# A four-stage convolution and attention kernel: the last image's end moved into the next stage, constants loaded earlier, moments placed elsewhere, loops written out

## The chip, the cores and the metric

The kernel runs on one core of a Trainium2 chip. The metric is the device time of one execution in microseconds (us), the median of several runs. The core has five engines with an instruction stream each: TensorE (PE, matmuls; PEld is its weight load), VectorE (DVE), ScalarE (ACT), GpSimd (POOL) and SyncE (SP), which here does nothing but issue DMAs. They wait for one another by semaphores only.

## The reference

The input x is 16 images of 64x64 pixels with 96 channels, in float32. Three layers follow one another, each behind a normalisation and with a residual:

```python
# per image, layer 0 (after a group normalisation)
xu = upsample(x)                              # band-limited, by FFT
h = coef0 + coef1 * (xu @ W1.T + b1) + coef2 * (xu @ W1.T + b1)**2
t1 = x + lowpass(h @ W2.T + b2)[::2, ::2]
# layer 1, attention part: 4096 tokens of an image, 96 -> 192 channels
X = fft(relu(bn1(layernorm(t1) @ w1.T)), axis=tokens)
xr = relu(X.real * diag(r) - X.imag * diag(i) + rb)
xi = relu(X.imag * diag(r) + X.real * diag(i) + ib)
t2 = t1 + bn2(real(ifft(xr + 1j * xi)) @ w2.T)
# layer 1, feed-forward part, every product and sum rounded to small floats
out = t2 + q(q(relu(q(layernorm(t2) @ q(W1).T)) @ q(W2).T))
```

The kernel takes the resampling on a 96x96 grid and the Fourier transforms as matrix products.

## The kernel before, in words

The program is four stages, one after another. Each stage is one block: all engines enter it together, and leave it when the slowest has finished its stream, SP with its stores landed. Images are worked on in pairs, 64 rows of each on 64 partitions. Between the stages everything goes through DRAM: t1 (the residual stream), rows, cols. SBUF and PSUM tiles live inside their stage, apart from inv1, inv2 and the two Fourier matrices fwd and back.

**Stage 1, `conv_layer` (tiles c_).** Each image is 24 slices of its upsampled grid. A slice goes up in width (L477), is split into two float32r parts by POOL (L405, L407), widened to 384 channels (L489 to L494), squared (ACT L639, DVE L738), narrowed (L508) and taken down in width (L521, kept in c_u by DVE at L758). SP sends each c_u to DRAM (zt, L307) and brings it back transposed as c_z (L316, one sixth of it at a time). When the last sixth is there, PE takes the rows down (`rows_down`, L532, six pieces), DVE adds the residual in c_res (`residual`, L766), and SP stores c_res to t1 (L297). For all images but the last, this end lies inside the next image's slices. For the last it stands alone behind everything. The twelve images of pairs 1 to 6 run in a hardware loop (`all_images`, `Fori` with three turns of two pairs) on SP, PE, ACT and DVE. POOL has them written out. L457 (`channel_sums`) stands once per pair in PE's stream.

**Stage 2, `attention_rows` (tiles r_).** SP loads one quarter of a pair's t1 as r_t (L889), then seven small constants (L917), then the other seven quarters of the first two pairs, then fwd and back (L923). DVE takes statistics of 8 token columns at a time (`stats`, L1102), POOL makes mean and root of them (L950 to L971), DVE folds the batch norm into the weights (L1143 to L1148, behind a wait for all seven constants) and normalises (L1117); PE transposes (L993), projects (L1005) and transforms along rows (L1020) and SP stores four DMAs per unit (L912) from a ring of four r_seg slots. There are 64 units.

**Stage 3, `attention_columns` (tiles m_).** SP loads the first group of m_a (L1267, four DMAs), then 23 constants (L1293), then the other groups. PE, ACT and DVE wait for all constants before anything.

**Stage 4, `finish` (tiles f_).** SP loads three constants (L1719), the first quarter of cols and t1 (L1690, L1694), four constants (L1722), then the rest; PE and DVE wait for all seven constants. Work goes in 64 steps of 8 token columns, software-pipelined. DVE's step n is: bias and relu of the hidden layer (f_y, L1980), normalise f_xh (L1969), second bias f_z (L2000), cast f_h (L1991), then `stats` (L1935), and in odd steps the small sums of `moments` between them (f_total L1943 to f_var L1955). POOL adds the residual (f_tn, L1754) as soon as f_z is there, and takes the root (f_rstd, L1747) as soon as f_var is there. All engines run the steps 2 to 49 in a hardware loop of three turns; the last sixteen are written out.

## Time and profile before

| | us |
|---|---|
| median of 3 runs (lowest, highest) | 3330.36 (3329.96, 3333.15) |
| the profiled execution: its own time | 3322.83 |
| its span | 3321.0 |
| stage 1, to the last residual of the last image | 0 to 1938.3 |
| stage 2, first load to last store issued | 1942.5 to 2309.6 |
| stage 3, first load to last store issued | 2312.4 to 2815.3 |
| stage 4, first load to the last addition | 2817.8 to 3312.5 |

The mean granted PE clock is 0.971 of full speed. The profiled execution took 7.5 us less than the median of the runs. A timeline row reads: start, duration, engine, line, operation, out<-in with shapes, count, and in brackets how long the engine sat idle before it and what ended that. SPq rows are DMAs being issued, not their transfers. "issue" means that the engine waited for nothing that the profile shows.

### The profile page before, as it was taken

The page shows a single profiled execution, that of the slowest core. Times are in us where ns is not written, and L with a number is a line of the kernel's source. Part 1 is how long each engine was busy: PE and PEld are TensorE (multiplying, and loading weights), DVE is VectorE, ACT ScalarE, POOL GpSimd, SP SyncE. Part 2 cuts the span into 40 slices and gives each one's busy share as a digit, 9 for nine tenths or more (in the row PEclk, how much of TensorE's full clock was granted, in tenths as well). Part 3 has the DMA queues.
Part 4 walks back from the last instruction along what each step waited for, and adds up shares of the span by engine and source line. Part 5 has one row for each costly group of instructions (what it writes and reads, how often), then busy time and mean ns, then how long its engine had stood idle before and what let it go on. Part 6 is the DMA issues. An engine that isn't in the chain of part 4 may idle for free. (4 is left out here: it accounts for less than half of the span.)

```text
span 3321.0 us, 108299 instructions
## 1 busy us (share of the span) xinstructions
PE 3041.6 (92%) x41592; PEld 2440.5 (73%) x41592; DVE 2141.0 (64%) x5527; ACT 1965.8 (59%) x3105; POOL 1221.3 (37%) x1693
## 2 busy tenths in 40 slices
PE   6999999999999999999999959997899998777776
PEld 5888888887888888888888836665788887334443
DVE  3645645545546546556455547775777776899997
ACT  3555555554555555555555426664677775688887
POOL 4524424424434334334233236663000000355555
PEclk9999999999999999999999979998999999999997
DMA  2434544454455255265335567775866662976752
GB/s 87 71 60 97 85 72 90 74 88 90 65 94 106 48 96 102 47 111 87 63 57 84 87 217 225 220 210 145 185 163 161 161 162 83 227 163 156 163 142 67
DMA packets 369593, 390.93 MB, mean 118 GB/s; under 512 B 193606, under 2 KB 333994, under 8 KB 368810
## 3 DMA queue, kind: packets, MB, share of 16 engines
q1 hardware_dynamic: 369066, 383.77, 53.8%
q8 instruction: 347, 5.69, 0.8%
q14 instruction: 180, 1.47, 0.2%
HBM read 220.09 MB, written 163.58 MB: 116 GB/s over the span
## 5 line engine op out<-in xcount | busy, mean ns | idle before, releaser
L738 DVE TENSOR_TENSOR c_s<-c_lin,c_ph 128x384 f32<-128x384 f32 x1152 | 638.5, 554 | 722.3 <-ACT c_lin L639 716.1
L639 ACT ACTIVATE c_lin<-c_ph,c_coef 128x384 f32<-128x384 f32 x1152 | 720.2, 670 | 474.7 <-PE c_ph L494 462.4
L508 PE MATMUL c_pv<-c_w,c_s 128*64 128x96 f32 x13824 | 657.6, 249 | 0.0
L508 PEld LDWEIGHTS c_pv<-c_w,c_s 128*64 128x64 f32 x13824 | 585.5, 137 | 96.5 <-issue 96.4
L405 POOL CAST c_x_hi<-c_xn 96x384 fp32r<-96x384 f32 x384 | 193.2, 503 | 1100.6 <-ACT c_xn L631 1098.5
L631 ACT ACTIVATE c_xn<-c_px,c_shift,c_rstd 96x384 f32<-96x384 f32 x384 | 254.3, 662 | 390.9 <-PE c_px L477 389.9
L489 PE MATMUL c_ph<-c_x_hi,c_w_hi 97*128 97x384 f32 x1152 | 430.7, 374 | 10.3 <-issue 8.8
L407 POOL TENSOR_TENSOR c_x_lo<-c_xn,c_x_hi 96x384 fp32r<-96x384 f32 x384 | 385.8, 1005 | 30.8
L494 PE MATMUL c_ph<-c_x_lo,c_w_hi 97*128 97x384 f32 x1152 | 392.2, 340 | 0.8 <-POOL c_x_lo L407 0.5
L490 PE MATMUL c_ph<-c_x_hi,c_w_lo 97*128 97x384 f32 x1152 | 389.8, 338 | 0.0
L489 PEld LDWEIGHTS c_ph<-c_x_hi,c_w_hi 97*128 97x128 f32 x1152 | 217.1, 188 | 76.2 <-issue 35.2
L1341 PE MATMUL m_px<-fwd,m_a 128*128 128x128 f32 x1584 | 202.1, 279 | 29.4 <-DVE m_rb L1496 25.2
L521 PE MATMUL c_pe<-c_v,c_down_w 128*64 128x192 f32 x2304 | 219.9, 326 | 1.1 <-DVE c_u L758 1.1
L494 PEld LDWEIGHTS c_ph<-c_x_lo,c_w_hi 97*128 97x128 f32 x1152 | 218.0, 189 | 0.8 <-POOL c_x_lo L407 0.8
L490 PEld LDWEIGHTS c_ph<-c_x_hi,c_w_lo 97*128 97x128 f32 x1152 | 218.2, 189 | 0.0
L1341 PEld LDWEIGHTS m_px<-fwd,m_a 128*128 128x128 f32 x1584 | 191.6, 193 | 35.2 <-issue 30.7
L1754 POOL TENSOR_TENSOR f_tn<-f_tn,f_z 128x768 f32<-128x768 f32 x64 | 163.3, 2552 | 141.9 <-DVE f_z L2000 141.9
L747 DVE TENSOR_TENSOR c_v<-c_pv,c_const_v 128x288 f32<-128x288 f32 x384 | 173.8, 453 | 42.5 <-PE c_pv L508 42.5
L1882 ACT ACTIVATE f_y<-f_pm 128x1536 f16<-128x1536 f32 x128 | 185.7, 1451 | 19.4 <-issue 12.2
L1737 POOL MEMSET f_power<- 128x16 f32 x1 | 0.1, 117 | 525.4 <-POOLq L1200 525.4
L1005 PE MATMUL r_ph<-r_w,r_tt 97*128 97x192 f32 x1024 | 189.0, 327 | 0.0
L521 PEld LDWEIGHTS c_pe<-c_v,c_down_w 128*64 128x64 f32 x2304 | 153.8, 137 | 15.7 <-issue 1.3
(143 smaller groups left out, 5168.3 us busy)
## 6 DMA issues: line engine op xcount, KB each, us to landing
rows<-r_seg SPq DMA_DIRECT2D x256, 192.0 KB, 3.1
zt<-c_u SPq DMA_DIRECT2D x384, 96.0 KB, 2.4
c_z<-zt SPq DMA_DIRECT2D x96, 384.0 KB, 6.9
m_a<-rows SPq DMA_DIRECT2D x96, 288.0 KB, 5.4
c_xl<-in_x SPq DMA_DIRECT2D x32, 768.0 KB, 5.2
c_res<-in_x SPq DMA_DIRECT2D x96, 256.0 KB, 4.2
t<-c_res SPq DMA_DIRECT2D x96, 256.0 KB, 3.1
r_t<-t SPq DMA_DIRECT2D x32, 768.0 KB, 5.5
```

The costliest lines, as they stand in the source:

```text
L405: nc.gpsimd.tensor_copy(x_hi[0:C, i % XS, :], xn[0:C, i % 2, :]).then_inc(hi_ready, 1)
L407: nc.gpsimd.tensor_tensor(x_lo[0:C, i % XS, :], xn[0:C, i % 2, :], x_hi[0:C, i % XS, :].bitcast(F32), ALU.subtract).then_inc(lo_ready, 1)
L489: nc.tensor.matmul(out, w1_hi[:, chunk], x_hi[:, i % XS, :], start=True, stop=False)
L490: nc.tensor.matmul(out, w1_lo[:, chunk], x_hi[:, i % XS, :], start=False, stop=False)
L494: nc.tensor.matmul(out, w1_hi[:, chunk], x_lo[:, i % XS, :], start=False, stop=True).then_inc(h_full, 1)
L508: last = nc.tensor.matmul(pv[SIDE * half:SIDE * (half + 1), i % 2, C * j:C * (j + 1)], s[:, i % 2, m, at:at + SIDE], w2[:, m, :], start=(m ...
L521: last = nc.tensor.matmul(pe_[SIDE * (r % 2):SIDE * (r % 2 + 1), to:to + 2 * C], down_w[:, n, :], v[:, at:at + 2, j, :], start=(j == GRID ...
L631: nc.scalar.activation(xn[0:C, i % 2, :], px[0:C, i % 2, 0:BN], ACT.Identity, bias=shift[:, par, b:b + 1], scale=rstd[:, par, b:b + 1]).th ...
L639: nc.scalar.activation(lin[:, m, :], ph[:, m, 0:BN], ACT.Identity, bias=coef[:, m, 1:2], scale=coef[:, m, 2:3]).then_inc(lin_ready, 1)
L738: nc.vector.tensor_tensor(s[:, i % 2, m, :], lin[:, m, :], ph[:, m, 0:BN], ALU.mult).then_inc(h_free, 1)
L1005: last = nc.tensor.matmul(ph[:, i % 2, j // 2, at:at + CH], tt[:, i % 2, 128 * j:128 * (j + 1)], w1[:, :], start=True, stop=True)
L1341: last = nc.tensor.matmul(px[:, c % 2, bank, col:col + 128], a[:, slot(at), 128 * u:128 * (u + 1)], fwd[:, at, :], start=True, stop=True)
```

## The change

It has four parts, and all computation stays.

1. The end of the last image (its last c_u sent, the last sixth of c_z loaded, six `rows_down`, six `residual`, the stores to t1) leaves stage 1 and is issued at the head of stage 2. The tiles it needs (down_h, c_z, c_u, c_res) are now allocated outside the stages; c_z shares its memory, called `wide`, with stage 3's output tile and half of stage 4's t. The six products go to the six banks of r_ph and r_pf instead of one bank in turn.
2. The 23 constants of stage 3 and the seven of stage 4 are loaded in stage 2, behind fwd and back, into tiles that live on; stages 3 and 4 wait for one count.
3. In stage 4 the first two parts of `moments` stand ahead of the two halves of `normalise`, and the third behind them, where all had stood among the `stats`.
4. The hardware loops of stages 1 and 4 are written out in Python.

```diff
@@ conv_layer @@
-        def all_images(engine, image, looped=True):
+        def all_images(engine, image):
             for b in range(2):
                 image(0, b, 0, b == 0, True)
...
-            if looped:
-                with engine.Fori(0, PAIRS // 2 - 1) as q:
-                    for j in range(2):
-                        pairs(2 * q + 1 + j, (1 + j) % 2)
+            for p in range(1, PAIRS - 1):
+                for b in range(2):
+                    image(p, b, p % 2, False, True)
...
             all_images(sp, image)
-            send(PAIRS - 1, 1, ND - 1)
-            load_z(PAIRS - 1, 1, ND // 2 - 1)
-            for piece in range(RPIECES):
-                store(PAIRS - 1, 1, piece)
-            sp.wait_ge(t1_stored, 32 * RPIECES * IMAGES)
@@ attention_rows @@
             def load_next(q, u, part):
+                if U * (q + 1) + u == PAIRS - 1 and part == 0:
+                    sp.wait_ge(sent["t1_stored"], 32 * RPIECES * IMAGES)
...
+            send_last()
             load(0, 0, 0)
             for tile, source in PRE:
                 sp.dma_start(tile, source).then_inc(loaded, 16)
+            load_last_z()
...
             for tile, source in next_constants:
-                sp.dma_start(tile, source).then_inc(next_loaded, 16)
+                sp.dma_start(tile, source, allow_slow_non_contiguous=True).then_inc(next_loaded, 16)
+            for piece in range(RPIECES):
+                store_last(piece)
...
-            pe.wait_ge(loaded, 16 * len(PRE))
-            pe.wait_ge(set_up, 5)
-            pe.wait_ge(fold, 3)
+            for f in range(NR):
+                rows_down(f)
+            pe.wait_ge(loaded, 16 * len(PRE))
+            pe.wait_ge(set_up, 5)
+            pe.wait_ge(fold, 3)
             transpose(0, 0)
+            pe.wait_ge(tail_kept, 4)
             step(0, 0, True)
...
                 if n == 1:
+                    for f in range(4):
+                        residual(f)
                     for b in range(2):
                         normalise(0, 0, b)
+                    for f in range(4, NR):
+                        residual(f)
@@ attention_columns @@
             load(0, 0)
-            for tile, source in PRE:
-                sp.dma_start(tile, source, allow_slow_non_contiguous=True).then_inc(loaded, 16)
@@ finish @@
-                with engine.Fori(0, PAIRS // U - 1) as q:
+                for q in range(PAIRS // U - 1):
...
-            for tile, source in PRE[0:3]:
-                sp.dma_start(tile, source, allow_slow_non_contiguous=True).then_inc(loaded, 16)
             load(0, 0, 0)
-            for tile, source in PRE[3:]:
-                sp.dma_start(tile, source, allow_slow_non_contiguous=True).then_inc(loaded, 16)
...
                 if there(n, more):
                     bias1(q, n)
-                if there(n + NORM, more):
-                    for b in range(2):
+                for b in range(2):
+                    if ready:
+                        moments(q, (n + 5) // 2, b)
+                    if there(n + NORM, more):
                         normalise(q, n + NORM, b)
+                if ready:
+                    moments(q, (n + 5) // 2, 2)
...
-                for stage in range(LN_STEPS):
-                    if ready:
-                        moments(q, (n + 5) // 2, stage)
-                    if stage < 2 and there(n + BACK - 1, more):
-                        stats(q, n + BACK - 1, stage)
+                for b in range(2):
+                    if there(n + BACK - 1, more):
+                        stats(q, n + BACK - 1, b)
```

SP's stream at the seam of stages 1 and 2, before (c_z is the last sixth, L297 the stores of the last image) and after (`wide` is c_z, `u` is c_u, `res` is c_res):

```order
L307 DMA zt<-c_u 64x384 x4
L316 DMA c_z<-zt 16x64x96
L297 DMA t<-c_res 64x1024 x6
L155 UNCONDITIONAL_BRANCH
L884 UNCONDITIONAL_BRANCH
L889 DMA r_t<-t 128x1536
L917 DMA r_ident<-in_ident 128x128
```

```order
L155 UNCONDITIONAL_BRANCH
L872 UNCONDITIONAL_BRANCH
L896 DMA zt<-u 64x384 x2
L877 DMA r_t<-t 128x1536
L937 DMA r_ident<-in_ident 128x128
L937 DMA r_row_fwd<-in_row_fwd 64x64 x2
L937 DMA r_w<-in_L_attn_w 96x192
L937 DMA r_w<-in_L_attn_bn_mean 1x192
L937 DMA r_gamma<-in_L_attn_bn_gamma 97x192
L937 DMA r_beta<-in_L_attn_bn_beta 97x192
L905 DMA wide<-zt 16x64x96
L877 DMA r_t<-t 128x1536 x7
```

The send, the load of the last sixth and the stores stand behind the seam now; the load is behind the first quarter of t1 and the seven constants, and the seven loads of t1 behind it are followed by fwd and back, the 30 moved constants and six stores of t1, and then by the first rows store.

PE's stream at the same seam, before and after:

```order
L508 MATMUL c_pv<-c_w,c_s 64x96 x18
L521 MATMUL c_pe<-c_v,c_down_w 64x192 x6
L532 MATMUL c_pe<-c_z,c_down_h 64x512 x12
L155 UNCONDITIONAL_BRANCH
L980 UNCONDITIONAL_BRANCH
L993 MATMUL r_pt<-r_ident,r_xh 96x128 x8
```

```order
L505 MATMUL c_pe<-c_v,c_down_w 64x192 x6
L155 UNCONDITIONAL_BRANCH
L1003 UNCONDITIONAL_BRANCH
L1060 MATMUL r_ph<-wide,down_h 64x512 x8
L1060 MATMUL r_pf<-wide,down_h 64x512 x4
L1013 MATMUL r_pt<-r_ident,r_xh 96x128 x8
```

The twelve products of the rows going down are now the first work of stage 2, into six banks.

DVE's stream in stage 4, one odd step and what follows it, before and after (`u` is f_xh now; ISA and REGISTER_ALU rows belong to waits on a loop variable):

```order
L1980 TENSOR_SCALAR f_y<-f_y,f_b1q 128x1024 x3
L1969 TENSOR_SCALAR f_xh<-f_tn,f_mean,f_rstd 128x96 x8
L2000 TENSOR_TENSOR f_z<-f_y,f_b2q 128x768
L1987 REGISTER_ALU
L1991 CAST f_h<-f_y 128x2048
L1942 ISA
L1943 TENSOR_TENSOR f_total<-f_st 128x16
L1944 TENSOR_TENSOR f_apart<-f_st 128x16
L1945 TENSOR_TENSOR f_inner<-f_st 128x16
L1932 REGISTER_ALU
L1935 BN_STATS f_st<-f_tn 128x6 x4
```

```order
L2027 TENSOR_SCALAR f_y<-f_y,f_b1q 128x1024 x3
L1990 TENSOR_TENSOR f_total<-f_st 128x16
L1991 TENSOR_TENSOR f_apart<-f_st 128x16
L1992 TENSOR_TENSOR f_inner<-f_st 128x16
L2016 TENSOR_SCALAR u<-f_tn,f_mean,f_rstd 128x96 x4
L1998 SCALAR_TENSOR_TENSOR f_between<-f_apart 128x16
L1999 TENSOR_SCALAR f_mean<-f_total 128x16
L2000 TENSOR_SCALAR f_within<-f_inner 128x16
L2016 TENSOR_SCALAR u<-f_tn,f_mean,f_rstd 128x96 x4
L2002 TENSOR_TENSOR f_var<-f_within,f_between 128x16
L2047 TENSOR_TENSOR f_z<-f_y,f_b2q 128x768
L2038 CAST f_h<-f_y 128x2048
```

The sum f_total stood behind the cast f_h, which follows f_z; it now stands ahead of f_z, behind f_y.

## Rows read from the trace of the kernel before

**Rows 1.** The page, part 1: busy us (share of span) and instructions.

```profile
PE 3041.6 (92%) x41592; PEld 2440.5 (73%) x41592; DVE 2141.0 (64%) x5527; ACT 1965.8 (59%) x3105; POOL 1221.3 (37%) x1693
```

**Rows 2.** Line 457, once per image pair: ns, first and last start.

```profile
L457 PE MATMUL c_pe<-c_image_mean,c_mean_c x2: 224/234/245, 647.4 to 647.5; 128*96 128x2 f32 x2
...
L457 PE MATMUL c_pe<-c_image_mean,c_mean_c x2: 224/234/245, 887.0 to 887.1; 128*96 128x2 f32 x2
...
L457 PE MATMUL c_pe<-c_image_mean,c_mean_c x2: 224/234/245, 1118.6 to 1118.7; 128*96 128x2 f32 x2
...
L457 PE MATMUL c_pe<-c_image_mean,c_mean_c x2: 224/234/245, 1358.1 to 1358.2; 128*96 128x2 f32 x2
```

**Rows 3.** Timeline at the convolution's jump back: start, duration, engine; [idle before].

```profile
753.00 0.68 PE L489 MATMUL c_ph<-c_x_hi,c_w_hi 97*128 97x384 f32 x1 [4.49 <-issue]
```

**Rows 4.** Timeline, convolution's end and row stage's start.

```profile
1911.80 0.56 DVE L758 COPY c_u<-c_pe 128x384 f32<-128x384 f32 x1 [1.51 <-PE c_pe L521]
1915.23 0.31 SPq L316 DMA_DIRECT2D c_z<-zt  x1
...
1921.82 1.97 PE L532 MATMUL c_pe<-c_z,c_down_h 96*64 96x512 f32 x4 [10.19 <-DMA c_z<-zt]
...
1942.54 0.38 SPq L889 DMA_DIRECT2D r_t<-t  x1
...
1945.88 0.77 SPq L917 DMA_DIRECT2D r_beta<-in_L_attn_bn_beta  x1
...
1955.15 0.36 DVE L1143 TENSOR_TENSOR r_gamma<-r_gamma,inv 97x192 f32<-97x192 f32 x1 [6.75 <-DMA r_beta<-in_L_attn_bn_beta]
...
1959.08 1.91 PE L993 MATMUL r_pt<-r_ident,r_xh 128*96 128x128 f32 x8 [21.47 <-DVE r_xh L1117]
```

**Rows 5.** Windows: busy by engine, PE clock, DMA share, GB/s; row stage's start.

```profile
1962.00:1964.00 2.00, 1.83 (x10) 1.56 (x10) 1.66 (x9) 0.57 (x1) 1.47 (x9) 0.81 1.01 421
```

**Rows 6.** Line 889, the t loads: ns of issuing one (least/median/most).

```profile
L889 SPq DMA_DIRECT2D r_t<-t x32: 375/522/3694, 1942.5 to 2219.8; - x32
```

**Rows 7.** Timeline, column stage's start.

```profile
2312.43 2.60 SPq L1267 DMA_DIRECT2D m_a<-rows  x4
...
2327.88 22.09 SPq L1267 DMA_DIRECT2D m_a<-rows  x19
...
2331.21 5.08 PE L1341 MATMUL m_px<-fwd,m_a 128*128 128x128 f32 x28 [25.23 <-DVE m_rb L1496]
```

**Rows 8.** Windows, column stage's start.

```profile
2320.00:2322.00 2.00, 0.00 (x0) 0.00 (x0) 0.00 (x0) 0.00 (x0) 0.00 (x0) 0.50 0.38 39
```

**Rows 9.** Timeline, last stage's start.

```profile
2817.85 1.16 SPq L1719 DMA_DIRECT2D f_row_back<-in_row_back  x2
...
2819.68 2.02 SPq L1690 DMA_DIRECT2D f_cols<-cols  x4
...
2829.95 1.56 PE L1785 MATMUL f_po<-f_cols,f_row_back 64*64 64x384 f32 x8 [16.00 <-DMA f_b2f<-in_L_ffn_b]
```

**Rows 10.** Timeline of POOL, last stage's loop jumping back, then two steps.

```profile
2981.64 2.91 POOL L1747 TENSOR_TENSOR f_rstd<-f_var,f_power 128x16 f32<-128x16 f32 x1 [1.91 <-DVE f_var L1955]
...
3000.60 3.09 POOL L1747 TENSOR_TENSOR f_rstd<-f_var,f_power 128x16 f32<-128x16 f32 x1 [1.92 <-DVE f_var L1955]
...
3014.78 3.09 POOL L1747 TENSOR_TENSOR f_rstd<-f_var,f_power 128x16 f32<-128x16 f32 x1 [1.91 <-DVE f_var L1955]
```

**Rows 11.** Timeline, last stage, two steps of its steady part.

```profile
3010.28 2.59 POOL L1754 TENSOR_TENSOR f_tn<-f_tn,f_z 128x768 f32<-128x768 f32 x1 [3.54 <-DVE f_z L2000]
...
3011.25 1.66 DVE L1943 TENSOR_TENSOR f_total<-f_st 128x16 f32<-128x16 f32 x1
...
3014.63 1.26 DVE L1980 TENSOR_SCALAR f_y<-f_y,f_b1q 128x1024 f16<-128x1024 f16 x3
...
3020.34 0.49 ACT L1899 ACTIVATE f_y<-f_pn 128x384 f16<-128x384 f32 x1 [1.94 <-PE f_pn L1822]
```

**Rows 12.** Line 1943, first sum of moments: least/median/most ns, count.

```profile
L1943 DVE TENSOR_TENSOR f_total<-f_st x32: 170/1654/1667, 2837.7 to 3271.6; 128x16 f32<-128x16 f32 x32
```

More of the change, by code:

```diff
@@ L434, in _ @@
             pool.wait_ge(bn_var, 2)
-            all_images(pool, image, False)
+            all_images(pool, image)
         @block.tensor
@@ L603, in _ @@
             columns_down(NB * end, ND - 1)
-            for f in range(NR):
-                if f:
-                    bank_free(end, "rows", f - 1)
-                else:
-                    bank_free(end, "down", ND - 1)
-                rows_down(end, f)
         @block.scalar
@@ L804, in _ @@
             keep_down(end, ND - 1, False)
-            for f in range(NR):
-                residual(end, f)
+    return {"u_sent": u_sent[(ND - 1) % US], "z_loaded": z_loaded, "res_loaded": res_loaded, "t1_stored": t1_stored}
 TR_W = 4
@@ L1785, in back @@
                         last = nc.tensor.matmul(po[to, b, 0:TR], row_back[rows, :] if first else ident[rows, rows],
-                                                (cols if first else t)[rows, u, at:at + TR], start=first, stop=not first)
+                                                (cols[rows, u, at:at + TR] if first else t[u][rows, at:at + TR]), start=first, stop=not first)
                 last.then_inc(o_full, 1)
```

167 lines of the change are left out of this document (106 added, 61 removed).

## The prediction

> **What bounds the kernel now.** I read the page's busy shares first: PE is busy 92% of the span, DVE 64%, ACT 59% [rows 1]. No engine but PE looks like a bound over the whole, but the four stages differ, and the change touches the seams, the loops and stage 4, so I went on by place. In stage 1 PE runs without a gap except at two places, and those are the loop's jumps back; a mark that comes once per pair shows them [rows 2, 3]. At the three seams every engine waits for loads [rows 4, 7, 9]. In stage 4 two steps take 14.18 us [rows 10], and DVE has no idle time in them while ACT waits 1.94 us for PE [rows 11]: DVE is the bound there.
>
> **Loops written out, stage 1.** The mark at line 457 comes at 647.4, 887.0, 1118.6 and 1358.1 [rows 2]. The distances are 239.6, 231.6 and 239.5 us. The first and the third contain a jump back, the second none, so a jump costs 8.0 and 7.9 us. The timeline shows of what it is made: PE stands 4.49 us for "issue" and starts again at half clock (a product of 0.68 us) [rows 3]. Written out there is no jump: **15.9 us** go. The pair without a jump runs in the same body, so the straight rate is the one between the jumps. Bounds: 15 to 18.
>
> **Loops written out, stage 4.** The roots before and behind a jump are 3000.60 - 2981.64 = 18.96 us apart, in the steady part 3014.78 - 3000.60 = 14.18 [rows 10]. A jump costs 4.78 us; three turns have two: **9.6 us**. Bounds: 8 to 11, as part of it may have covered other waits.
>
> **The last image's end.** Before: the last c_u is copied at 1912.36 (1911.80 + 0.56), the load of the last sixth is issued at 1915.23 and its first product starts at 1921.82, 6.6 us later; stage 2 begins at 1942.54, and its first transposition at 1959.08 [rows 4]. That is 46.7 us from the last copy to the first transposition. After: stage 2 begins some 0.5 us after the copy, at 1912.9 (an estimate, SP was through with everything else). SP issues the send (1.1 us), the first t load and the seven constants, which took from 1942.54 to 1946.65 (1945.88 + 0.77) [rows 4], so 4.1 us, and then the last sixth, at about 1918.1. It lands 6.6 us later if nothing is in its way, 1924.7. But the constants before it landed 8.5 us after their last issue (DVE's fold starts at 1955.15), and the sixth is queued behind them and ahead of 5.4 MB of t loads. The two bounds are 6.6 and 15.1 us (the constants' 8.5 and then its own 6.6); I take 10, near to the constants' 8.5, so 1928. PE then does twelve products without a gap: 1.97 us for each piece of two at half clock [rows 4]. In the row stage's start the clock rose inside the window that begins 3 us after PE's first work (mean 0.81 in it) [rows 5]; if it does so here, 4.5 us at half clock (2.3 pieces) and 3.7 pieces at 1 us make 8.2 us, if not, 11.8. The four residuals that DVE has to do before its first normalisation, and that normalisation, end at the same time. So the first transposition comes at 1936.5 (1934 to 1943) instead of 1959.1: **22 us** go, with bounds 16 to 25. DVE's other two residuals (0.7 us each) lie under PE's first projection. What hid nothing before and hides nothing now is the block change itself.
>
> **The constants of stage 3.** Before: first m_a load issued at 2312.43, the other groups at 2327.88, PE starts at 2331.21 [rows 7]. After: PE needs the first group alone, whose transfers end near 2320.8 (DMA share 0.38 in 2320 to 2322) [rows 8]. With some 0.3 us for the wait, PE starts at 2321: **10 us** go (9 to 11). The next groups are issued right behind the first, 12.9 us earlier than now, so they aren't the next bound.
>
> **The constants of stage 4.** Two issues go ahead of the first cols load and four behind it. The first part is 2819.68 - 2817.85 = 1.83 us, the four are about 2 us; PE started at 2829.95 [rows 9]. PE waited for the last of the four [rows 9]. Without them the first cols and t1 load is the last thing awaited, and everything in SP's stream moves up by the issues taken away, 3.8 us; I take **3.5 us** (2.5 to 4.5).
>
> **The 30 constants in their new place** cost SP 30 issues at the 0.52 us median of a t load [rows 6], 16 us, and the stores of t1 about 4. Without a rise SP is free for the first rows store at about 1928 + 20 = 1948. The ring has four slots of 5.5 us (353 us from 1959.08 to 2312.43 for 64 units [rows 4, 7]), so PE would wait only if the first store were later than about 1964. I cost them at nothing; the cover is that ring, and the price if it is gone is a rival below.
>
> **Moments.** In the steady part DVE's f_total takes 1.66 us. It is issued at 3011.25, while POOL's addition f_tn runs from 3010.28 to 3012.87, and it ends at 3012.91, with POOL [rows 11]. Over all 32 the median is 1654 ns and the least 170 [rows 12]: the three ahead of the loop and the first in it had no addition beside them. So DVE stands 1.48 us in 28 of 32. In its new place f_total comes behind f_y of the same step. POOL's addition of the step before takes 2.59 us. From its start to the next f_y there are 3014.63 - 3010.28 = 4.35 us with moments between (1.66 and six short sums of some 0.08, 2.1 in all), so 2.25 without; f_y's own 1.26 makes 3.5 [rows 11]: POOL is idle by then. The other sums cost what they did. But f_y now starts 0.34 us ahead of the addition's end in this step too; between nothing and 0.34 I take 0.1. DVE's sum for two steps is 14.18 - 1.48 + 0.1 = 12.8 us. Is something late next? ACT's own work is 14.18 - 1.94 = 12.24 us [rows 11], under that. Its wait is for products of DVE's cast, and shrinks as DVE's steps do: it has 0.5 us left, so the next bound is close by, but under. So the period falls by 1.38 us, 28 times 1.38 is 38.6, and I take **37 us**, a little less for the first steps, in which the engines fill up. Bounds: 18 (the period falls by half of it) and 41 (28 times the whole 1.48).
>
> **The sum**: 15.9 + 9.6 + 22 + 10 + 3.5 + 37 = 98.0 us. Against the profiled execution's own 3322.8 us that gives 3224.8; the runs' median lies 7.5 above that execution, and the change takes nothing out that would alter this, so 3330.4 - 98.0 = **3232 us**.
>
> **A rule that speaks against the new place.** The row first: POOL's root f_rstd starts at 3014.78, 0.15 us after the first of three f_y, and takes 3.09 us; the three f_y take 1.26 us [rows 10, 11], the same as elsewhere without POOL beside them. So a root doesn't stop an f_y that was there first, and it doesn't hold off the two behind it. In the new order the root follows the addition immediately, as the moments are done early, and meets f_y just as f_y is waiting for the addition's end. The Trainium skill ("SBUF — State Buffer", section "Who interferes with whom") says that a DVE instruction in a two-port mode and a GpSimd instruction exclude each other, and that the one that issues second is blocked for the whole of the other. By that rule a root that comes first would hold f_y for its whole time; by the row it doesn't. In microseconds, from the rows: f_y would wait 3.0 us more in each pair of steps, 28 times, 84 us. That is rival B.
>
> **Rivals.**
> A. *The moments' wait goes, but another takes its place.* The chain from DVE's cast through PE and ACT back to f_y then binds at about 13.5 us per two steps. For it: ACT's slack of 0.5 us is thin, and a stretch of PE at half clock is longer than that [rows 3]. Against: ACT waits 1.94 us now. Half of the 37 us are lost: 3250; if all, 3269.
> B. *The root holds f_y.* 3232 + 84 = 3316. Against it is the row above, for it the rule.
> C. *The last sixth lands behind the t loads.* It is queued between constants and seven loads of 768 KB; at 14.8 us, or with PE at half clock throughout, stage 2 starts 6 to 10 us later: 3240.
> D. *Slower: SP is blocked by the moved constants.* One issue of a t load took 3.69 us in place of 0.52 [rows 6]. If all 32 constants and the six stores cost that, SP reaches the first rows store at 1926 + 38 x 3.69 = 2066, lands it some 9 us later at 2075, and PE, stopped at 1964, has lost 111 us: 3343. The break-even is an issue of 3.3 us. Against: the same constants were issued in 0.4 to 0.6 us in their old places, though there with emptier queues.
> E. *It does not do what it says*: the stall at the jumps belongs to something else, such as instruction supply, and comes back in the straight code. Then 25 us stay: 3257. Against: the last 16 steps and the last pair are straight already and run at the loops' rate.
>
> **How the numbers follow.** Forecast 3232, with 3216 to 3243 as its own spread: 0.60. A 0.17 (with 0.05 of it at 3262 or above), C 0.09, B 0.04, D 0.02, E 0.04, a larger gain than my bounds 0.04. The range 3214 to 3260 holds the forecast, C, E and most of A, and leaves out B, D, the worst of A and the larger gain, about 0.15 together. A change of 0.2%, 6.7 us, is about what a measurement of this kernel can tell from none. Only D ends above 3337: slower 0.02; same 0.01; faster 0.97.
>
> **What would show it.** In the profile after: pairs at line 457's successor 231.6 us apart throughout; the first transposition of stage 2 about 24 us behind the last c_u copy, with twelve products in one run ahead of it; the first PE work of stage 3 about 9 us behind its first load; f_total at 0.18 us in all 32; roots of stage 4 12.8 us apart. Wrong would be: a root period at or above 13.5, f_y longer than 1.4 us, an idle PE between the fourth and eighth unit of stage 2, or SP issues of constants above 1 us.

## The result and the profile after

| | before | after |
|---|---|---|
| median of the runs (range), us | 3330.16 (3327.02 to 3333.15) | 3240.60 (3236.45 to 3244.72) |
| profiled execution, its span, us | 3322.83, 3321.0 | 3241.68, 3238.9 |
| mean granted TensorE clock | 0.971 | 0.983 |

The ratio is 0.9731, with a 95% interval of 0.9714 to 0.9748. The change takes 89.6 us off; 98.0 were forecast. PE is busy 93% of the span now (92% in [rows 1]):

```profile
PE 3019.5 (93%) x41592; PEld 2429.0 (75%) x41592; DVE 2102.3 (65%) x5527; ACT 1965.3 (61%) x3105; POOL 1217.6 (38%) x1693
```

Between marks that both traces have, the two spans divide as follows. The last column is the prediction's term.

| stretch | before | after | gain | forecast |
|---|---|---|---|---|
| start to the end of the last u copy | 1912.36 | 1896.57 | 15.8 | 15.9 |
| to the first transposition of stage 2 | 46.72 | 27.37 | 19.4 | 22 |
| to the first m_a load | 353.35 | 363.04 | **-9.7** | 0 |
| to PE's first product of stage 3 | 18.78 | 8.45 | 10.3 | 10 |
| to PE's first product of stage 4 | 498.74 | 495.90 | 2.8 | 3.5 |
| to the last root | 444.43 | 399.61 | 44.8 | 46.6 |
| to the end | 46.62 | 47.96 | -1.3 | with the line above |
| sum | 3321.0 | 3238.9 | 82.1 | 98.0 |

So the sum overshot the traces by 15.9 us, and the row stage, on which no term stood, holds 9.7 of them. The medians differ by 7.5 us more than the spans, mainly because the profiled execution of before was quicker than the usual one (experiment 8). The -1.3 of the last line is no effect of the change: nine traces of versions with the new stage 4 take 46.5 to 48.6 us there.

**Stage 1.** The mark of [rows 2] in the changed kernel, now at line 441 (ns, first and last start in us):

```profile
L441 PE MATMUL c_pe<-c_image_mean,c_mean_c x2: 224/234/245, 646.9 to 647.0; 128*96 128x2 f32 x2
...
L441 PE MATMUL c_pe<-c_image_mean,c_mean_c x2: 224/234/245, 879.3 to 879.4; 128*96 128x2 f32 x2
...
L441 PE MATMUL c_pe<-c_image_mean,c_mean_c x2: 224/234/245, 1110.9 to 1111.0; 128*96 128x2 f32 x2
```

The pairs are 232.4 and 231.6 us apart, where the pair with a jump took 239.6 [rows 2]. Some 0.8 us is left at the first jump's place; other traces of straight programs show 231.9 to 233.5 us there, and what makes it is not in the rows.

**From stage 1 to 2.** Timeline of the changed kernel (start, duration, engine, line; in brackets the idle time before and what ended it):

```profile
1896.01 0.56 DVE L736 COPY u<-c_pe 128x384 f32<-128x384 f32 x1 [1.52 <-PE c_pe L505]
...
1902.25 3.93 SPq L905 DMA_DIRECT2D wide<-zt  x1
...
1906.23 7.36 SPq L877 DMA_DIRECT2D r_t<-t  x7
...
1913.63 0.36 DVE L1189 TENSOR_TENSOR r_gamma<-r_gamma,inv 97x192 f32<-97x192 f32 x1 [9.47 <-DMA r_beta<-in_L_attn_bn_beta]
...
1915.79 6.08 PE L1060 MATMUL r_ph<-wide,down_h 96*64 96x512 f32 x16 [19.96 <-DMA wide<-zt]
...
1923.94 1.30 PE L1013 MATMUL r_pt<-r_ident,r_xh 128*96 128x128 f32 x8 [0.35 <-DVE r_xh L1155]
```

Against [rows 4]: the copy ends at 1896.57, and SP comes to the last sixth at 1902.25, as forecast (4.1 us of constants behind send and load). Then two things differ. Issuing it takes 3.93 us in place of 0.31, and its products start 13.5 us after the issue began, where I had taken 10. The constants landed at 1913.63, 11.5 us after their last issue ended, where 8.5 had been seen.

**The row stage.** SP's issues, same view:

```profile
1913.62 0.44 SPq L944 DMA_DIRECT2D fwd<-in_col_fwd  x1
...
1916.67 4.63 SPq L944 DMA_DIRECT2D m_w<-in_L_attn_w  x1
...
1927.50 4.40 SPq L944 DMA_DIRECT2D m_ib<-in_L_attn_ib  x1
1931.94 3.78 SPq L944 DMA_DIRECT2D m_w<-in_L_attn_w  x1
...
1943.60 0.44 SPq L944 DMA_DIRECT2D m_r<-in_L_attn_r  x1
...
1949.69 4.54 SPq L915 DMA_DIRECT2D t<-res  x6
1954.42 1.75 SPq L931 DMA_DIRECT2D rows<-r_seg  x2
```

The 32 constants, two of them large, occupy SP from 1913.62 to 1949.69, 36.1 us; I had taken 16. Single ones cost up to 4.63 us; the same kind costs 0.44 at the end, when what was queued ahead has drained. Ahead of the 30 small ones are the seven t loads of 768 KB and also fwd and back, 2112 KB each, together 9.6 MB; the prediction speaks of the t loads' 5.4 alone. The first rows store is issued at 1954.42. ACT, PE and one of the windows in which PE stops (busy us of PE, PEld, DVE, ACT, POOL with counts; PE's clock, DMA share, GB/s):

```profile
1960.66 0.81 ACT L1107 ACTIVATE r_seg<-r_pf 128x768 f32<-128x768 f32 x1 [8.30 <-DMA rows<-r_seg]
```

```profile
1961.58 1.56 PE L1042 MATMUL r_pf<-r_h,r_row_fwd 64*64 64x384 f32 x8 [7.38 <-issue]
```

```profile
1958.00:1962.00 4.00, 0.42 (x4) 0.33 (x8) 0.00 (x0) 1.33 (x3) 0.00 (x0) 0.53 0.88 239
```

ACT waits 8.30 us for a rows store to give back its segment slot, and PE stands 7.38 us and then starts at half clock (0.53 in 1958 to 1962). The end of "What would show it" named just this as what would make the prediction wrong: an idle PE between the fourth and eighth unit, and issues of constants above 1 us.

**From stage 2 to 3, and 3 to 4**, timeline:

```profile
2286.98 14.23 SPq L1318 DMA_DIRECT2D m_a<-rows  x13
...
2295.43 4.79 PE L1389 MATMUL m_px<-fwd,m_a 128*128 128x128 f32 x23 [14.96 <-DMA m_a<-rows]
```

```profile
2782.97 1.93 SPq L1741 DMA_DIRECT2D f_cols<-cols  x4
...
2791.33 1.56 PE L1832 MATMUL f_po<-f_cols,f_row_back 64*64 64x384 f32 x8 [12.16 <-DMA wide<-t]
```

PE starts 8.45 and 8.36 us behind the first load; in [rows 7] it was 18.78, in [rows 9] 10.27 behind the first cols load and 12.1 behind the first constant, which was the first load then: 3.7 us less.

**Stage 4.** Roots on POOL, then f_total over the whole kernel (least/median/most ns), then two steps of the steady part:

```profile
2829.88 3.82 POOL L1794 TENSOR_TENSOR f_rstd<-f_var,f_power 128x16 f32<-128x16 f32 x1 [13.16 <-DVE f_var L2002]
...
2845.14 3.09 POOL L1794 TENSOR_TENSOR f_rstd<-f_var,f_power 128x16 f32<-128x16 f32 x1
...
2857.94 3.09 POOL L1794 TENSOR_TENSOR f_rstd<-f_var,f_power 128x16 f32<-128x16 f32 x1
```

```profile
L1990 DVE TENSOR_TENSOR f_total<-f_st x32: 172/173/188, 2799.1 to 3185.3; 128x16 f32<-128x16 f32 x32
```

```profile
2998.59 1.36 DVE L2027 TENSOR_SCALAR f_y<-f_y,f_b1q 128x1024 f16<-128x1024 f16 x3
...
2998.84 3.09 POOL L1794 TENSOR_TENSOR f_rstd<-f_var,f_power 128x16 f32<-128x16 f32 x1
...
3004.68 1.36 DVE L2027 TENSOR_SCALAR f_y<-f_y,f_b1q 128x1024 f16<-128x1024 f16 x3
...
3005.97 0.17 DVE L1990 TENSOR_TENSOR f_total<-f_st 128x16 f32<-128x16 f32 x1
```

The roots are 12.80 apart (2845.14 and 2857.94, and so on to the last; 14.18 in [rows 10]), without a jump, and f_total takes 0.17 us in all 32 (1.65 in [rows 12]). One interval behind the start-up is longer: 15.26 between the fourth root and the fifth, 2829.88 and 2845.14.

### The profile page after: what moved, and what is told of

Its sections match the earlier page's. It is cut to its first block and busy times, and to the rows that moved or that the text cites. A ratio compares the mean times of both kernels' runs of the same rounds, so it can differ in the third digit from the quotient of the medians.

```text
span 3238.9 us, 102671 instructions
## 1 busy us (share of the span) xinstructions
PE 3019.5 (93%) x41592; PEld 2429.0 (75%) x41592; DVE 2102.3 (65%) x5527; ACT 1965.3 (61%) x3105; POOL 1217.6 (38%) x1693
```

## Experiments

Each ran beside the kernel before on the same chip; gains between two versions are read from medians and, piece by piece, from the traces. The median of before itself lay between 3325.8 and 3331.2 us in the different series, so a difference of medians between versions of different series is uncertain by some 5 us, and a small one rests on the traces.

### 1 and 2: is it the constants' issues that stop PE?

Late constants:

```diff
-            for tile, source in next_constants:
+            for tile, source in next_constants[0:2]:
...
                     if g % 2 == 0:
                         load_next(q, g // 2 // PARTS, g // 2 % PARTS)
+                    if q == 1:
+                        for tile, source in next_constants[2 + 2 * g:4 + 2 * g]:
+                            sp.dma_start(tile, source, allow_slow_non_contiguous=True).then_inc(next_loaded, 16)
```

> The changed kernel with one edit: the 30 small constants of stages 3 and 4 are not issued ahead of the row stage's first stores, but two at a time behind the stores of the second turn. Theory (SP was held up by these issues, 36 us for 32 of them, so the ring of four segment slots ran full and PE stood 7.4 us and restarted at half clock): the idle PE between 1954 and 1962 is gone, the row stage is back from 363.0 us to about 353.5, and the kernel takes 3231 (3229 to 3234). Rival 1 (the stores themselves or the saturated DMA engines hold the ring, not the issues): PE still stops near 1954 for over 4 us, 3237 or more. Rival 2 (the issues cost the same wherever they stand, and fill the ring in the second turn instead): 3240, with an idle PE some 90 us later.

Measured: 3228.75 us (3227.9 to 3238.05), ratio to before 0.9703 (0.9684 to 0.9722). Two of the constants' issues in their new place, and ACT's segment copies from 1940 to 2260 (busy, mean ns, idle before and its cause):

```profile
2027.23 0.62 SPq L954 DMA_DIRECT2D m_w<-in_L_attn_w  x1
...
2065.06 0.60 SPq L954 DMA_DIRECT2D m_ib<-in_L_attn_ib  x1
```

```profile
L1110 ACT ACTIVATE r_seg<-r_pf 128x768 f32<-128x768 f32 x60 | 48.7, 812 | 6.8 <-PE r_pf L1045 1.1
```

No copy waits for a rows store any more. PE's stop is gone (it has 0.2 us of idle time in 1965 to 2255), and from the first transposition to the first m_a load pass 353.7 us in place of 363.0. The same loads cost 0.45 to 0.8 us each here, with the DMA engines at a share of 0.77 to 0.81; one larger one took 1.77. So busy engines alone don't make an issue slow.

The constants doubled, the second set into tiles that nobody reads:

```diff
-            constants_ = [..., *middle_pre, *last_pre]
+            constants_ = [..., *middle_pre, *last_pre,
+                          *column_constants(matrices, nc, w, '_again')[1],
+                          *finish_constants(matrices, nc, w, k, '_again')[1]]
```

> The changed kernel with the 30 small constants loaded twice, the second set into tiles that nobody reads, right behind the first. Theory (the ring has no slack left, so each further issue ahead of the first rows store moves PE's stop one for one): 30 issues at the 0.45 to 0.60 us of the last ones of the first set are 13.5 to 18 us, PE's idle time near 1954 grows from 7.4 to 21 to 25 us, and the kernel takes 3256 (3253 to 3260). Rival (the stop belongs to the DMA engines' load, which is down to a share of 0.24 by 1940 to 1950): idle time about as before, 3241 to 3245.

Measured: 3255.69 us (3251.3 to 3258.42), 15.1 above the changed kernel. SP's first rows store, and PE:

```profile
1968.49 3.32 SPq L931 DMA_DIRECT2D rows<-r_seg  x4
```

```profile
1975.85 1.56 PE L1042 MATMUL r_pf<-r_h,r_row_fwd 64*64 64x384 f32 x8 [23.57 <-issue]
```

The first rows store went from 1954.42 to 1968.49 and PE's stop from 7.38 to 23.57 us. Thirty issues more at about half a microsecond come back one for one. Both together show the cause: the issues ahead of the first rows store, not the traffic. In the changed kernel DMA's load is small at the time, 0.24 of the engines' time in 1940 to 1950. How much of the slow issues is owed to the t loads ahead of them and how much to fwd and back was not tried apart.

### 3 and 7: the moments

In the changed kernel, back to the old place; and in the kernel before, the new place alone (the same lines with signs turned, not shown):

```diff
-                for b in range(2):
-                    if ready:
-                        moments(q, (n + 5) // 2, b)
-                    if there(n + NORM, more):
+                if there(n + NORM, more):
+                    for b in range(2):
                         normalise(q, n + NORM, b)
-                if ready:
-                    moments(q, (n + 5) // 2, 2)
...
+                for stage in range(LN_STEPS):
+                    if ready:
+                        moments(q, (n + 5) // 2, stage)
+                    if stage < 2 and there(n + BACK - 1, more):
+                        stats(q, n + BACK - 1, stage)
```

> The changed kernel with the moments of stage 4 back in their old place behind the quantisation. Theory (f_total was held by POOL's addition for 1.5 us, once for two steps): f_total is back at 1.66 us, the roots 14.18 apart in place of 12.81, 28 times 1.37 is 38.4, so 3279 (3275 to 3282). Rival (the shorter period came with the loop written out, not with the place of the moments): roots stay under 13.5 apart, under 3262.

Measured: 3278.84 us (3278.0 to 3280.07), 38.2 above the changed kernel. f_total:

```profile
L1990 DVE TENSOR_TENSOR f_total<-f_st x32: 178/1658/1667, 2800.3 to 3225.6; 128x16 f32<-128x16 f32 x32
```

f_total is held again (1.658 us), and the roots are 14.17 apart (2988.20 and 3002.37). In five of the later steps f_total takes 0.18 to 0.19 us beside POOL's addition, and the next sum, f_apart, is held for 1.66 us in its place; the period is the same. The rival, that the straight program had shortened it, falls.

> The kernel before with one part of the change alone: the moments of stage 4 beside the scaling. Theory (the parts add up, and the moments' gain needs neither the straight program nor the other parts): roots 12.81 apart within a turn, 28 times 1.37 is 38.4, so 3331.2 - 38.4 = 3293 (3290 to 3296). Rival (the jumps cover part of the wait, or the loop's turns hold the period): 3298 or more.

Measured: 3292.72 us (3290.32 to 3300.29), ratio 0.9905 (0.9885 to 0.9924) to a before of 3325.8 in the same rounds: 33.1 us, of 38.4 expected; the time lies in the forecast range only because before was 5.4 us quicker here than the 3331.2 that the range was reckoned from. Two roots with a jump between them:

```profile
2974.20 2.91 POOL L1747 TENSOR_TENSOR f_rstd<-f_var,f_power 128x16 f32<-128x16 f32 x1
...
2992.17 3.09 POOL L1747 TENSOR_TENSOR f_rstd<-f_var,f_power 128x16 f32<-128x16 f32 x1
```

Within the turn that follows the roots are 12.80 apart (2992.17 and 3004.97), as expected, so the moments' gain needs nothing else. But this jump costs 17.97 - 12.80 = 5.17 us and the next, from 3081.81 to 3100.84, 6.2, where they had cost 4.78 and 5.2. It isn't shown that the old wait had covered part of the jump: a second trace of the kernel before shows 4.3 and 4.8 (experiment 8), and experiment 6, with the moments in the new place too, 4.3 twice. From PE's first product of stage 4 to the last root pass 409.58 us in place of 444.43, 34.9 less.

### 6: the loops rolled again in the changed kernel

```diff
-            for p in range(1, PAIRS - 1):
-                for b in range(2):
-                    image(p, b, p % 2, False, True)
+            with engine.Fori(0, PAIRS // 2 - 1) as q:
+                for j in range(2):
+                    pairs(2 * q + 1 + j, (1 + j) % 2)
...
-                for q in range(PAIRS // U - 1):
+                with engine.Fori(0, PAIRS // U - 1) as q:
                     for n in range(2, UNITS + 2):
                         step(q, n, True)
```

> The changed kernel with both loops rolled again (three turns each, all engines but GpSimd in stage 1). Theory (each turn costs an instruction stall at its jump): two jumps in stage 1 at 7.95 us and two in stage 4 at 4.8 to 5.2 us are 26 us: 3266.5 (3264 to 3269). Rival 1 (the straight program has a stall of its own that the loop had not): under 3258. Rival 2 (the stall belongs to something else than the jump): 3240 to 3243.

Measured: 3268.81 us (3264.45 to 3273.36), 28.2 above the changed kernel by the medians and 23.7 by the two traces; the stall belongs to the jump. What in the jump makes PE stand is not in the rows. Pairs in stage 1 are 239.2 and 239.7 apart again at the two jumps (marks at 643.3, 882.5, 1114.1 and 1353.8). Stage 4, roots around its first jump:

```profile
2951.26 2.91 POOL L1803 TENSOR_TENSOR f_rstd<-f_var,f_power 128x16 f32<-128x16 f32 x1
...
2968.39 3.09 POOL L1803 TENSOR_TENSOR f_rstd<-f_var,f_power 128x16 f32<-128x16 f32 x1
```

They are 17.13 apart, 4.3 more than the 12.80 in a turn; the second costs as much. Stage 4 from PE's first product to the last root takes 407.47 us, 7.9 more than in the changed kernel's trace, and to the end 454.1 us, where nine traces with a straight stage 4 take 446.8 to 449.0: the two jumps cost 5 to 7 us there, less than the 8.6 between the roots. The difference lies mostly ahead of the steady part, where the first three intervals between roots take 27.4 us together, and 28.1 to 29.7 in straight code.

### 4, 5 and 12: what holds up the last image's end

The last sixth ahead of the seven constants:

```diff
             load(0, 0, 0)
+            load_last_z()
             for tile, source in PRE:
                 sp.dma_start(tile, source).then_inc(loaded, 16)
-            load_last_z()
```

> The changed kernel with one edit: the load of the last sixth of the last image goes ahead of the row stage's seven constants. Theory (the sixth landed 13.5 us after its issue began, for it was queued behind the constants' slow transfers): its issue takes 0.3 to 0.6 us in place of 3.93, it lands 7 to 8 us after it, near 1908, PE's twelve products are done by 1916.5, the constants land near 1915 and the first transposition starts near 1919 in place of 1923.9: 4 to 5 us less, 3236. Rival (the transfers share the engines whatever their order, and the first transposition needs both the constants and the residuals): within 1 us of the changed kernel, 3240 to 3241.

Measured: 3239.75 us (3238.35 to 3243.09), 0.9 below the changed kernel, so no difference that can be measured. The timeline, and one window in the wait for the constants:

```profile
1898.16 0.31 SPq L905 DMA_DIRECT2D wide<-zt  x1
...
1901.90 2.23 SPq L938 DMA_DIRECT2D r_beta<-in_L_attn_bn_beta  x1
...
1905.65 6.75 PE L1060 MATMUL r_ph<-wide,down_h 96*64 96x512 f32 x16 [11.26 <-DMA wide<-zt]
...
1912.66 0.36 DVE L1189 TENSOR_TENSOR r_gamma<-r_gamma,inv 97x192 f32<-97x192 f32 x1 [7.49 <-DMA r_beta<-in_L_attn_bn_beta]
...
1918.95 1.91 PE L1013 MATMUL r_pt<-r_ident,r_xh 128*96 128x128 f32 x8 [4.84 <-DVE r_xh L1155]
```

```profile
1905.00:1908.00 3.00, 2.35 (x6) 0.77 (x8) 0.17 (x2) 0.00 (x0) 1.97 (x10) 0.50 0.09 27
```

The time is the one of the rival, "within 1 us". The first half of the theory holds all the same: the sixth is issued in 0.31 us and its products start 7.5 us later. But the constants land about as late as before (1912.66 against 1913.63), 10.8 us after the last one's issue began, and PE waits 4.84 us for them behind its twelve products, in which it loses its clock (the transposition group takes 1.91 us in place of 1.30). And of the 3.5 us that the first transposition gained behind the copy (23.8 in place of 27.4), the row stage gives back 2.3: ACT's wait for a rows store is 9.1 us in place of 8.3. The window shows something odd: while DVE and with it the first transposition still lack the constants, the 16 DMA engines have a mean share of 0.09, one and a half engines. That led to experiment 12.

Two loads split, in the changed kernel:

```diff
-               (w1[C:C + 1, :], line("L1_attn_bn1_mean")), (gamma[:, :], wide("L1_attn_bn1_gamma")),
-               (beta[:, :], wide("L1_attn_bn1_beta"))]
+               (w1[C:C + 1, :], line("L1_attn_bn1_mean")),
+               (gamma[0:C, :], wide("L1_attn_bn1_gamma")), (gamma[C:C + 1, :], line("L1_attn_bn1_gamma")),
+               (beta[0:C, :], wide("L1_attn_bn1_beta")), (beta[C:C + 1, :], line("L1_attn_bn1_beta"))]
```

> The changed kernel with one edit: the two broadcast loads that fill 97 partitions (gamma and beta of the row stage) are each split into one of 96 partitions and one of a single partition, nine issues in place of seven. In the version with the last sixth ahead of them they landed 10.8 us after the last one's issue began while the 16 DMA engines stood at a mean share of 0.09. Theory (97 rows don't divide over the engines, so one or two of them carry a whole transfer, and the last sixth queues behind it): the constants land within 5 us of the last one's issue, the sixth is issued in under 1 us and lands within 8 us, and the first transposition starts 19 to 22 us behind the copy's end in place of 27.4, so 5 to 8 us less: 3234. Rival (a broadcast from one row of 768 bytes is slow in itself, or the latency is that of the small loads): 27 us behind the copy as before, 3240.

Measured: 3234.25 us (3232.27 to 3235.62), ratio 0.9714 (0.9696 to 0.9732): 6.3 us under the changed kernel from two more issues. The intervals of the two ratios overlap; the gain rests on the traces, where the first transposition comes 6.9 us earlier and each stretch behind it is as before within 1.3 us.

```profile
1901.95 0.64 SPq L938 DMA_DIRECT2D r_beta<-in_L_attn_bn_beta  x2
1902.71 0.32 SPq L906 DMA_DIRECT2D wide<-zt  x1
...
1903.07 3.55 SPq L878 DMA_DIRECT2D r_t<-t  x7
...
1904.83 0.36 DVE L1190 TENSOR_TENSOR r_gamma<-r_gamma,inv 97x192 f32<-97x192 f32 x1 [0.40 <-DMA r_beta<-in_L_attn_bn_beta]
...
1909.24 5.83 PE L1061 MATMUL r_ph<-wide,down_h 96*64 96x512 f32 x16 [13.36 <-DMA wide<-zt]
...
1917.14 1.30 PE L1014 MATMUL r_pt<-r_ident,r_xh 128*96 128x128 f32 x8 [0.35 <-DVE r_xh L1156]
```

The constants land 2.9 us after their last issues began in place of 12.1, the sixth is issued in 0.32 us (3.93), its products start 6.5 us later (13.5), the seven t loads are issued in 3.55 us (7.36), and the first transposition comes 20.5 us behind the copy (27.4). So the slow transfers were the two of 97 partitions, and all that stood behind them in the queue was slow on their account. That one engine at a time carried them is in the traces too. Of 1905.5 to 1908.0 in experiment 4 the view of DMA has 76 packets, all but one of 768 bytes, which is one row of gamma or beta, and a share of 0.07, that is 1.1 engines. With the split, in 1902.5 to 1904.4, 6.9 packets are under way at a time. The trace of the kernel before has the same stretch, 80 packets of which 78 have 768 bytes, ahead of DVE's fold of [rows 4]:

```profile
1947.00:1950.50 3.50, 0.00 (x0) 0.00 (x0) 1.38 (x8) 0.00 (x0) 1.43 (x8) 0.50 0.06 17
```

The Trainium skill ("DMA: Bandwidth & Descriptors", section "Why a DMA increments its semaphore by 16 and not by 1") has a load use the largest number of engines up to 16 that divides the slowest dimension of both its sides; 97 is prime, which makes one engine. By that rule, the trace agrees: one busy engine of 16 would be a share of 0.06, and the rows show 0.06 and 0.07. PE's stop in the row stage is still there (7.1 us): the constants of stages 3 and 4 again take SP 36.0 us.

The seven constants loaded in the last image of stage 1, the sixth right behind the first t load, on top of the late constants of experiment 1:

```diff
                 for x in range(2):
                     send(p, b, x)
+                if p == PAIRS - 1 and b == 1:
+                    for tile, source in row_pre:
+                        sp.dma_start(tile, source).then_inc(rows_loaded, 16)
...
             send_last()
             load(0, 0, 0)
-            for tile, source in PRE:
-                sp.dma_start(tile, source).then_inc(loaded, 16)
             load_last_z()
```

> The version with the 30 constants behind the second turn's stores, and in addition the seven constants of the row stage are loaded in the last image of stage 1, so that the load of the last sixth is issued right behind the send and the first t load. Theory (what is left between the last copy of u and the first transposition is the wait for the seven constants' slow transfers): the last sixth lands 7.4 us after its issue, PE's twelve products follow at once, and the first transposition starts 19 to 20 us behind the copy's end in place of 27.4, so 8 us less than the version with late constants alone (3228.75): 3221 (3219 to 3224). Rival (the seven loads disturb the last image by as much as they save behind it, since they take some 10 us of the DMA engines wherever they stand): 3227 to 3230, with a later last copy of u.

Measured: 3225.91 us (3222.64 to 3226.91), ratio 0.9695 (0.9679 to 0.9711).

```profile
1906.25 6.83 PE L1070 MATMUL r_ph<-wide,down_h 96*64 96x512 f32 x16 [11.29 <-DMA wide<-zt]
...
1915.15 1.30 PE L1023 MATMUL r_pt<-r_ident,r_xh 128*96 128x128 f32 x8 [0.35 <-DVE r_xh L1165]
```

The copy ends at 1895.69 and the first transposition stands 19.5 us behind it, as expected. The copy's end is 1.2 us later than in experiment 1, as the rival says in kind, but inside the 1894.1 to 1897.1 of all straight versions. The time lies between the two forecasts, 3219 to 3224 and 3227 to 3230: besides the copy, the row stage took 355.6 us in place of 353.7, and stage 3 took 1.3 and stage 4 up to the last root 1.0 more than in experiment 1.

### 8: why the first profile of before was 7.5 us quicker than its median

> The kernel before once more, for a second trace: the profiled execution of before took 3322.8 us, 7.5 less than the median of the other runs. Theory (executions differ in stage 1, which is the longest and waits for loads most often, while stages 2 to 4 repeat within 1 us): the last copy of u ends later than 1912.4 by about as much as this span is longer than 3321.0. Rival (the differences lie in stage 3 or 4): the copy within 1 us of 1912.4 and the difference behind 2312.

Measured: span 3326.9, 5.9 more than the first. The theory falls: the copy ends at 1912.24, 0.12 earlier than in the first trace. The rival has the copy right and the place wrong in the main, for the difference is 3.55 us in the row stage (356.90 us), 1.6 in stage 3 and 0.7 behind it. Of the row stage's, 1.94 us is one stop of PE in its fifth unit, which the first trace doesn't have:

```profile
1983.48 1.24 PE L1005 MATMUL r_ph<-r_w,r_tt 97*128 97x192 f32 x6 [1.94 <-issue]
```

What made it is not in the rows. Spans of one program differ by 3 to 6 us, and a single trace is off its median by as much.

### 9 to 11: three versions side by side

The changed kernel, the late constants, and these with early row constants once more, each as it was.

> The changed kernel once more, on the same chip and in the same rounds as the two versions that beat it, so that the three can be compared with each other: 3240 (3237 to 3244). Its row stage again stands for 7 to 8 us near the fourth unit.

> The version with the 30 constants behind the second turn's stores once more. Theory (the slow issues cost the stall): 9 to 12 us under the changed kernel of the same rounds, without an idle PE in the row stage. Rival (the first comparison was flattered by executions that differ by 5 us): under 6 us.

> The version that also loads the row stage's seven constants in stage 1 once more. Theory (the first transposition came 7.9 us earlier behind the copy, and nothing takes it back): 7 to 8 us under the version with late constants of the same rounds. Rival (the row stage gives some back, as its loads and its t1 stores now collide with the first units; its first run showed 355.6 us in place of 353.7): 3 to 5 us under it.

Measured: 3240.49 (3239.77 to 3242.38), 3233.53 (3228.78 to 3235.19) and 3223.78 us (3222.1 to 3230.53). The late constants are worth 7.0 us here by the medians, short of the 9 to 12 expected and above the rival's 6, with a first comparison of 11.9; the ranges of the two don't overlap. By the traces the row stage is 361.9 us in the first of these three and 353.3 in the second, 8.6 less; PE's stop in the first is 6.2 us, where 7 to 8 were expected. The early row constants add 9.7 us by the medians, with ranges that overlap, and 6.3 by the traces, where 7 to 8 were expected: the first transposition comes 8.9 us earlier behind the copy, the copy itself 1.4 later, and the row stage takes 0.9 more. That version, 3224 to 3226 in its two series, is the fastest that ran, with a ratio of 0.9697 (0.9684 to 0.9711). The split loads were not tried together with the late constants.

## Why the prediction was right or wrong, point by point

- **Stage 1's jumps**, 15.9: measured 15.1 between the same marks (942.3 us before, 927.2 after), and the rolled version shows them again at 7.6 and 8.1. Right, but for 0.8 us that stay in the straight program.
- **Stage 4's jumps**, 9.6: too large by some 3 us. The second was not in the rows read and costs 5.2, so 10.0 between the roots of the old trace. But up to the end of the stage the two cost 5 to 7 us in the new order (experiment 6), and 6.1 in the old one (491.1 us before, 484.9 in experiment 3), since straight code takes longer ahead of the steady part, and in experiment 3 behind the last root too. With the 37.3 us that the moments bring up to the end this makes the 43.5 us of the table, where 46.6 were forecast. "As part of it may have covered other waits" points at such a loss; the bounds of 8 to 11 don't hold it.
- **The last image's end**, 22 (16 to 25): 19.4. The sum's steps hold up to the issue of the sixth (1902.25, to 0.1 us what the prediction's 1918.1 gives less 15.8), and PE's twelve products took 7.8 us (8.2). What failed is "I take 10" for the landing: it was 13.5, of which 3.9 is the issue itself. I had bounded it from the constants' 8.5 us, but never asked why transfers of 73 KB take 8.5. Experiment 12 gives the reason and takes it away; the trace of before already had 3.5 us at a DMA share of 0.06 in that wait.
- **Stage 3's constants**, 10: 10.3. **Stage 4's constants**, 3.5: 2.8 in the table, in a stretch that differs by up to 2.5 us between straight versions (494.8 to 497.3), and 3.7 from the stage's first load. Right.
- **The 30 constants**, cost at nothing: this is the step that failed. "SP 30 issues at the 0.52 us median of a t load, 16 us": it was 36.1 for the 32, as the small ones are queued behind 9.6 MB of t loads, fwd and back. That an issue waits there for room in the queue is argued; the traces show that the same load of 0.5 KB (m_ib) costs 4.40 us there and 0.43 at the end. The sixth's issue and the seven t loads made SP another 3.6 and 3.7 us late. The first rows store, forecast at 1948 on the old scale (1932 on the new), came at 1954.4, when PE had just stopped (1954.2), and had still to land: PE stood 7.4 us and lost its clock, 9.7 us in all. This is rival D's mechanism at a third of its price per issue: 36.1 / 32 is 1.13 us against 3.69. I had the row with 3.69 us, in the t loads [rows 6], and set it aside because the constants had been cheap in their old place. I had also priced only the point from which D makes the change a loss, 3.3 us an issue, and not the one from which it costs anything: SP had 1964 less 1926 for 38 issues, 1.0 us each, or 0.8 if the store's landing is given the 9 us of D.
- **Moments**, 37 (18 to 41): 38.2 by the medians of experiment 3, and 36.2 by its trace up to the last root (435.78 less 399.61). The guess of 0.1 us for the start of f_y under the addition is what the rows show: three f_y take 1.36 us in place of 1.26. The forecast's "28 times" is 26 in the traces of experiment 3 and after: 26 intervals gain 1.37 us each, the last one 0.6, one is no gain but a loss (15.26 in place of 14.20), and one of the first gains 1.2.
- **Rival A** falls: DVE is busy all of 25.61 us of four steps (two periods) and ACT 24.41, so DVE is still the bound, and ACT has 0.6 us per period left, close by as said.

```profile
2986.03:3011.64 25.61, 21.25 (x217) 11.73 (x216) 25.61 (x99) 24.41 (x29) 16.32 (x8) 1.00 0.81 186
```

- **Rival B** falls: the root at 2998.84 runs for 3.09 us, and the three f_y, which begin 0.25 us ahead of it, are through at 2999.95, so that the last two started while the root ran (0.475 us is the median of one). The eight pieces of f_xh behind them lie under the root too, at 0.32 us each as elsewhere. The Trainium skill ("SBUF — State Buffer", section "Who interferes with whom") has a DVE instruction in a two-port mode and one of GpSimd exclude each other, and has a DVE instruction with two SBUF inputs contend with a GpSimd one that reads SBUF. For POOL's addition the traces agree: f_total, which adds two parts of f_st, takes 1.66 us beside it in place of 0.17. For the root they don't, here as in [rows 10, 11], and the measurement decides.
- **Rival E** falls by the profile after, in which the steady rates of the straight code have no such stall, and by experiment 6. **Rival C** happened in part: the sixth landed late, by what was ahead of it, not by the t loads behind it.
- **The median** came out 8.6 us above the forecast and not 15.9, since the profiled execution of before was 7.3 us quicker than its median and that of after 1.1 slower. To start from the median was right, though the reason given, "the change takes nothing out that would alter this", treats a chance of one execution as a property of the kernel. Some 6 to 7 of the 15.9 us are that chance and no error of a term: against the second trace of before (3326.9, experiment 8) the change takes 88.0 us off, and the row stage loses 6.1. Against the late constants in the same series it loses 8.6.

## What to carry to other kernels

Moving loads ahead of a stage costs their issues on the queue that they join, and an issue behind much queued data can cost ten times as much as elsewhere: price it between the median and the slowest row of that queue (0.52 and 3.69 us here, 1.13 measured), ask at which price it costs anything at all, and compare with the first store that stands behind it and the slots that cover it. When a transfer of some 70 KB takes 8 us or more, look at its number of partitions before accepting the time. And read the offset between one profile and the median of runs as noise unless a second trace shows it again: two traces of one program differed by 3.5 us in a single stage here.

## What the hardware showed that was not expected

- Two broadcast loads of 97 partitions took 12.1 us from the start of the last one's issue to landing, and held up what followed in the queue; as 96 and 1 partitions they took 2.9 (experiment 12). Their packets of 768 bytes went one after another, at a share of 0.06 to 0.07 of the 16 engines.
- Issuing a load of 0.5 KB costs SP 0.43 us with little queued and up to 4.40 us (6.15 in experiment 12) behind 9.6 MB; in all 36 us for 32 issues, in two programs.
- A turn's jump cost 7.6 to 8.1 us in stage 1, in seven of the eight jumps of four traces, and 10.6 in one (experiment 7). In stage 4 it cost 4.3 to 6.2 between the roots, and the two together 5 to 7 by the length of the stage.
- POOL's power function doesn't hold up DVE's f_y beside it, but POOL's addition holds up one of DVE's small sums, f_total or f_apart behind it, for all of its rest.
